# Encoder attention: query and key blocks turned into runs of 8 tokens, and three weight and bias fills in another order

## The diff under test

The transposes of queries and keys write W1 in another order: block n of 128 columns still holds 8 tokens, but inside it position = 8 x chunk + token, so that 8 tokens lie side by side. The transpose of the values is as before. The order of the key positions is restored by Exp, which reads its PSUM tile with a rearranged pattern and writes in the old order; that of the query positions by the value products, which write PSUM with a rearranged pattern (16 numbers apart). Besides, the fill `("bias", 3)` goes ahead of `("w1T", 1)` and `("w2T", 1)`, one fill fewer stands ahead of the scores, one more behind the value products, and two of the three idle matmuls there are gone.

```diff
-TURNS = ([("ff", 0), ("bias", 0), ("bias", 1), ("w1T", 0), ("bias", 2), ("w2T", 0), ("w1T", 1), ("w2T", 1), ("bias", 3)]
+TURNS = ([("ff", 0), ("bias", 0), ("bias", 1), ("w1T", 0), ("bias", 2), ("w2T", 0), ("bias", 3), ("w1T", 1), ("w2T", 1)]
@@ TensorE
             keep_warm(2)
             turn(7, 8)
             keep_warm(1)
-            turn(8, 9)
             pe.wait_ge(e_q, 1)
             pe.wait_ge(e_k, 1)
...
-            turn(9, 10)
-            turn(10, 11)
+            turn(8, 10)
...
-                        mm(tl[32 * g:32 * g + 32, P * n4:P * n4 + P], vk[:, n4, 32 * g:32 * g + 32], W2[:, 1024 + P * c:1024 + P * c + P])
+                        mm(tl[32 * g:32 * g + 32, P * n4:P * n4 + P].rearrange("p (t c) -> p c t", c=HA), vk[:, n4, 32 * g:32 * g + 32],
+                           W2[:, 1024 + P * c:1024 + P * c + P])
...
-            turn(11, 12)
-            keep_warm(3)
+            turn(10, 12)
+            keep_warm(1)
@@ ScalarE
-            turn(5, 9)
+            turn(5, 8)
...
-                        ins = act.activation(W0[:, P * c:P * c + P], tl[:, P * n:P * n + P], ACT.Exp,
+                        ins = act.activation(W0[:, P * c:P * c + P].rearrange("p (t c) -> p t c", c=HA),
+                                             tl[:, P * n:P * n + P].rearrange("p (c t) -> p t c", c=HA), ACT.Exp,
                                              bias=s16[:, 0, 4 * g + n4:4 * g + n4 + 1])
...
-            turn(9, 12)
+            turn(8, 12)
@@ VectorE
             def turn(s, part, turned):
 
                 c = slice(8 * part.start, 8 * part.stop)
-                dve.transpose(W1[0:R, 512 * s:512 * s + 512].rearrange("p (t c) -> p c t", t=32)[:, c, :],
-                              padded[:, 16 * s + c.start:16 * s + c.stop, :]).then_inc(turned, 1)
+                chunks = padded[:, 16 * s + c.start:16 * s + c.stop, :]
+                if s == 2:
+                    dve.transpose(W1[0:R, 1024:1536].rearrange("p (t c) -> p c t", t=32)[:, c, :], chunks).then_inc(turned, 1)
+                else:
+                    dve.transpose(W1[0:R, 512 * s:512 * s + 512].rearrange("p (n c t) -> p c n t", c=HA, t=8)[:, c, :, :],
+                                  chunks.rearrange("p c (n t) -> p c n t", t=8)).then_inc(turned, 1)
```

## What the kernel has to compute

```python
def _encoder_block(x, Wq, bq, Wk, bk, Wv, bv, Wo, bo, rel_bias, W1, b1, W2, b2):
    q = x @ Wq.T + bq
    k = x @ Wk.T + bk
    v = x @ Wv.T + bv
    qm = q.reshape(d_batch * NB_HEADS, q_len, d_head)     # d_head = 8
    km = k.reshape(d_batch * NB_HEADS, q_len, d_head)
    vm = v.reshape(d_batch * NB_HEADS, q_len, d_head)
    att = jnp.einsum('nqd,nkd->nqk', qm, km)
    att = jax.nn.softmax(att, axis=-1)
    ...
    att_out = jnp.einsum('nqk,nkd->nqd', att + batch_pos, vm)
    att_out = att_out.reshape(d_batch, q_len, d) @ Wo.T + bo
    att_block = layer_normalize(att_out + x)
    ff = (att_block @ W1.T + b1) @ W2.T + b2
    return layer_normalize(ff + att_block)
```

## Where the time went without the edit

| what | us |
|---|---|
| time, median of 3 runs | 215.17 (214.93 to 215.48) |
| the profiled execution, first to last instruction (span) of its slowest core | 212.1 |
| spans of the 8 cores | 211.8 to 212.1 |
| encoder, from the bias addition to queries and keys to the reordered heads | 185.9 to 195.7 of the span |
| busy: TensorE, VectorE, ScalarE, GpSimd | 200.2, 166.4, 148.8, 66.7 |

### One profiled run, no edit

The page is one execution under the profiler, slowest core; times in us unless marked ns, Lnnn a source line. Parts: engine busy times, 40 slices in busy tenths (PEclk is TensorE's granted clock), DMA queues, the critical chain, the costliest instruction groups (busy, mean ns, idle before and its releaser), DMA issues.

```text
span 211.9 us, 3900 instructions; the slowest of 8 cores (211.8 to 212.1 us)
## 1 busy us (share of the span) xinstructions
PE 200.2 (95%) x1309; PEld 149.3 (70%) x1309; DVE 166.4 (79%) x452; ACT 148.8 (70%) x282; POOL 66.7 (31%) x90
## 2 busy tenths in 40 slices
PE   7899979999999999999999999999999989998993
PEld 2476757688788888888888888888766465675542
DVE  2699959668899789899789899989865466697572
ACT  3568647986789879999879789798736184255540
POOL 4153992399830266520365420000010111100300
PEclk9999999999999999999999999999999999999999
DMA  5999976000000000000193000000040000000000
GB/s 57 307 272 99 308 256 201 2 2 0 0 0 3 2 0 3 2 0 0 21 295 108 0 2 0 5 0 0 0 114 0 3 2 0 3 0 3 0 0 6
DMA packets 7090, 10.99 MB, mean 52 GB/s; under 512 B 768, under 2 KB 4512, under 8 KB 6944
## 3 DMA queue, kind: packets, MB, share of 16 engines
q1 hardware_dynamic: 6640, 10.38, 18.3%
q10 hardware_dynamic: 432, 0.38, 0.7%
HBM read 10.72 MB, written 0.03 MB: 51 GB/s over the span
## 4 chain that ended last, share of the span: by engine, by line
PE 77%; DVE 9%; ACT 5%; DMA 3%; issue 3%; POOL 1%; SPq 0%; POOLq 0%; DVEq 0%; ACTq 0%
PE ps_s L528 26%; PE ps_o L528 24%; PE mx L528 19%; PE setup L528 5%; DMA xf<-in_ctx 3%; DVE stats L1369 2%; ACT wvo L1098 1%; DVE arena L1648 1%; ACT prob L1150 1%; ACT L1175 1%; DVE mv L1375 1%; DVE Ql L1426 1%; DVE xf L1383 1%; POOL lrs L1844 1%; ACT arena L1273 0%
## 5 line engine op out<-in xcount | busy, mean ns | idle before, releaser
L1150 ACT ACTIVATE prob<-ps_s,maskb 128x512 f32<-128x512 f32 x68 | 46.9, 690 | 5.9 <-PE ps_s L528 4.9
L1156 ACT CAST probh<-prob 128x512 fp32r<-128x512 f32 x68 | 42.2, 620 | 9.9 <-PE ps_o L528 7.9
L1433 DVE CUSTOM_DVE_ANT_0 junk<-mx,maskrow 128x512 bf16<-128x512 f32 x64 | 41.8, 688 | 7.3 <-PE mx L528 7.2
L454 POOL TENSOR_TENSOR probl<-prob,probh 128x512 fp32r<-128x512 f32 x25 | 32.2, 1294 | 23.2 <-ACT probh L1156 23.2
L454 DVE TENSOR_TENSOR probl<-prob,probh 128x512 fp32r<-128x512 f32 x42 | 31.2, 748 | 2.6 <-ACT probh L1156 2.2
L528 PE MATMUL ps_s<-Ql,xTh 128*128 128x512 f32 x68 | 27.4, 403 | 0.6 <-ACT prob L1150 0.4
L528 PE MATMUL mx<-xTh,Qh 128*128 128x512 f32 (+1 forms) x80 | 26.6, 392 | 0.3
L528 PE MATMUL ps_s<-Qh,xTl 128*128 128x512 f32 x68 | 26.8, 394 | 0.0
L528 PE MATMUL ps_s<-Qh,xTh 128*128 128x512 f32 x68 | 26.8, 394 | 0.0
L528 PE MATMUL ps_o<-probl,xh 128*128 128x512 f32 x63 | 25.5, 405 | 0.0
L528 PE MATMUL ps_o<-probh,xl 128*128 128x512 f32 x63 | 24.7, 392 | 0.0
(11 more groups left out here) (357 smaller groups left out, 353.1 us busy)
## 6 DMA issues: line engine op xcount, KB each, us to landing
w2q<-in_w SPq DMA_DIRECT2D x1, 1152.0 KB, 14.0
xf<-in_ctx SPq DMA_DIRECT2D x2, 512.0 KB, 7.9
xf<-in_ctxT SPq DMA_DIRECT2D x1, 1024.0 KB, 5.7
wkT<-in_ctx SPq DMA_DIRECT2D x1, 1024.0 KB, 6.1
wsq<-in_squares SPq DMA_DIRECT2D x1, 652.0 KB, 9.1
prob<-in_swiglu_out SPq DMA_DIRECT2D x1, 576.0 KB, 4.9
arena<-in_Wkv SPq DMA_DIRECT2D x1, 512.0 KB, 10.9
arena<-in_Wout SPq DMA_DIRECT2D x1, 512.0 KB, 12.3
```

The lines of the kernel that those rows point to most:

```text
L454: eng.tensor_tensor(probl[:, n % 3, :], prob[:, n % 3, :], probh[:, n % 3, :].bitcast(F32), ALU.subtract).then_inc(s_pl[low_engine(n)], 1)
L1150: act.activation(prob[:, n % 3, :], ps_s[n % 2][:, :], ACT.Exp, bias=maskb[:, i:i + 1]).then_inc(s_exp, 1)
L1156: act.copy(probh[:, n % 3, :], prob[:, n % 3, :]).then_inc(s_ph, 1)
L1433: mx_done(dve.tensor_tensor_reduce(junk[:, MX_NUMBER[step] % MXB, :], mx[:, :], maskrow[:, 512 * c:512 * c + 512], 1.0, -3.0e38, ALU.add, ...
```

## Expected

The encoder's scores wait for TensorE's fills and VectorE's transposes; shortening both starts them about 0.45 to 0.5 us earlier, nothing changing behind. The sum, 0.5 us or 0.23% off, gives 214.7 us, range 214.1 to 215.4.

## Measured

Change in run time: -0.31%.

The changed kernel takes 214.08 us in the median of 17 runs, the kernel before 215.04 us beside it. Three of the 17 runs of the kernel before took 234 to 237 us, in a slower state of the chip, and the ratio leaves them out. The ratio of the compared runs is 0.9969, with a 95% interval of 0.9955 to 0.9983: faster by 0.17% to 0.45%, or by 0.67 us of the 215.17 us of before.

A forecast was written before the change was run, and what follows sets the result against it.

The forecast's parts named there:

- Two engines end together, and both halves are needed: Ahead of the encoder's scores (188.40 us): TensorE's bias fill ends 188.37, VectorE's transposes 188.34; shortening one brings next to nothing.
- TensorE's weight fill taken from in front of the scores: Ahead of the encoder's scores, one fill of four transposes leaves: 0.60 us, about 0.45 us of it not overlapped.
- The transposes: VectorE's key and query transposes fall from 1032 ns to nearly 716 ns: 0.25 to 0.3 us less each.
- No cost in Exp and the value products: Behind the scores, no change expected; strongest counter-case: 0.1 us more per Exp, 0.3 us for products, about 215.8 us.
- The bias fill moves forward and stays: On TensorE ahead of the scores, the bias fill comes earlier but remains there; whole sum 0.5 us off the path.

## Afterwards

### Why the prediction held in its number and missed half of the mechanism

The forecast was 214.7 us, 0.23% faster, from one chain: the scores of the encoder wait for two engines that end together, TensorE with a bias fill and VectorE with two transposes; the change shortens both, so the scores come about 0.5 us earlier; nothing changes behind them. Measured was a ratio of 0.9969 (0.9955 to 0.9983), which is 214.5 us from the 215.17 us of before; the median itself was 214.08 us. Below, a span is the time of one core from its first to its last instruction, the middle span the median over all cores and runs of a kernel, and a fall a core with a mean granted clock under 0.995.

**Two engines end together, and both halves are needed: right.** From the bias addition to the first score the kernel before takes 2.49 us. With the runs of 8 tokens and the fills as they were it took 2.40 us, with TensorE's fills last in the chain of waits, and the device time was 1.0006 of before; with the new fills and the old layout it took 2.49 us, with VectorE's transposes last; with both 1.94 us, 0.55 us less. The middle span goes from 211.9 to 211.4 us only with both.

**TensorE's weight fill taken from in front of the scores: right.** Expected were 0.45 us. TensorE's work ahead of the scores ended 2.46 us after the start of the bias addition before (188.37 less 185.91) and 2.00 us after it now (188.43 less 186.43).

**The transposes: right, and slightly under-sized.** Expected were 0.25 to 0.3 us off each; a transpose fell from 1032 to 682 ns, 0.35 us, the pair from 1.93 to 1.30 us. What counts is that each number is written beside a second one: with runs of 2 tokens it took 683 ns as with runs of 8. The Trainium skill (page "SBUF — State Buffer", section "Door 1: The DMA port swizzle") tells that SBUF has lines of 16 bytes and needs two hits in a line for the full rate; 1032 ns with numbers 64 bytes apart, and 683 ns with pairs of 8 bytes, agree with it.

**No cost in Exp and the value products: right.** 277 ns for a value product in both kernels, 388 and 390 ns for an Exp, 7.27 us from the first score to the reordered heads in both.

**"The bias fill moves forward and stays", with 0.5 us off the path as the whole sum: this step failed.** It took the order of the fills as a matter of time alone, and put its effect on the clock and on the device time outside the spans at nothing. The bias fill consists of 32 matmuls of 8 columns, and the change puts it right behind a stretch in which TensorE does short products between waits. There the granted clock falls to its lower level in some cores. In one profiled core of a kernel with this order (pairs of tokens in place of 8) it fell after 186 us, at the end of the bias fill, and came back after 192 us; a weight fill took 1.06 us instead of 0.60 us, and the span was 213.8 us beside 211.1 to 212.1 us for the other cores. The whole change had a fall in 16 of 29 runs, the kernel before in 1 of 70. It is the place of the bias fill that does it: with a weight fill ahead of it no core fell in 12 runs; with the bias fill first and everything else of the fills as before, one fell in 3 of 7, on the same chip. With two idle matmuls ahead of it no core fell in 12 runs either, though the change itself was not run beside these. The Trainium skill (page "TensorE: Matmul & The Clock Gate", section "What's actually happening") states that the clock is gated by how busy the array has been of late, and that its watch runs free of the kernel's start; a fall that comes in some cores and runs and not in others agrees with that.

**What made the device time shorter.** The falls take the gain of the spans back: the median of the slowest span is 212.3 and 212.6 us with the whole change, 212.2 to 212.4 us before. The 16 runs of the change with a fall took 214.75 us in the median, the 13 without one 213.62 us, with a slowest span of 211.8 us. The device time fell because the part of it that lies outside the spans (device time less the slowest span) shrank, from 2.6 or 2.7 us to 1.8 us. This 0.9 us is the main cause of the measured outcome, and the encoder's 0.55 us is not. Three kernels show it. With the layout in runs of 8 and only the bias fill moved to the first place, the middle span was 211.8 us and the time 0.9964 of before, as with the whole change. With the whole change and two idle matmuls moved ahead of the bias fill, the spans kept all of their gain (211.4 us in the middle, slowest 211.9 us) and had no falls, but 2.9 us lay outside, and the time was 0.9999 of before. With the whole change and a weight fill ahead of the bias fill it was 2.8 us and 0.9983. So the predicted number was met by luck, as a sum of three terms of which the prediction had one: about 0.5 us off the spans, 0.5 to 0.8 us given back by the falls in the median, 0.9 us off outside.

**What stays open.** Why the part outside the spans is short is not settled. In each of the four kernels with the bias fill directly behind the short products (falls in 3 of 7 runs or more) it was 1.8 us, steady to 0.1 us and also in the runs without a fall; in the other five it varied between 1.8 and 3.6 us, with medians of 2.6 to 2.9 us. Exchanging the two weight fills of the kernel before did not change it (2.6 us), so it is not moved by just any other order. That the two go together from kernel to kernel is shown. A fall in itself does not make the part short: in the one run of the kernel before that had a fall it was 2.98 us. The spans cover no work in that part, and nothing tells when the cores started beside each other, so that a cause there is not shown. Nor was it tried whether it is the 8 columns of these matmuls or something else about the bias fill that lets the clock fall.

### What to carry to other kernels

When two engines reach a wait together, look for both chains in the trace and shorten both, or leave it: each half alone took at most 0.1 us off the spans here. Before you move a piece of TensorE's work, ask what it does to the granted clock and not only how long it takes: many narrow matmuls behind a sparse stretch made the clock fall in some cores, and with a wide fill or two idle matmuls ahead of them no core fell in 12 runs each. Set the device time beside the spans of the cores in every run: a gain of half a microsecond within the program and one outside of it look the same in the median.

### What the runs showed of the hardware that was not expected

- A VectorE transpose in 32x32 blocks, of 64 partitions and 512 columns of fp32, takes 1032 ns when its successive results go 64 bytes apart, and 683 ns as soon as they go in pairs side by side; runs of 8 (682 ns) bring nothing more.
- A core's granted clock fell to half for some microseconds in a program that is busy on TensorE for 95% of its span, in 10 of 136 cores of the first 17 runs of the change; the cores with a mean clock of 0.992 had a median span of 212.85 us, and the two with 0.983 had 213.5 and 214.6 us, beside 211.4 us for the others. Both falls that a trace shows began during the bias fill or within 0.5 us of its end.
- The device time exceeds the slowest span by a part that the order of three fills and the place of two idle matmuls near the end of the program moved between a steady 1.8 us and a varying one with medians of 2.6 to 2.9 us.
